# Other residues of the tiles' addresses in an fp32r attention and channel-mix kernel

### Which function is being tuned?

```python
xn = _layernorm(x, axis=-1)
x = x + attn(xn, Wk, bk, Wq, bq, Wv, bv) + ffn(xn, W_r, W_k, W_v, mu_r, mu_k)

# attn: q, k, v are x @ W.T + b
scores = jnp.einsum('bqd,bkd->bqk', q, k) * d ** (-0.5)        # causal mask, softmax
return jnp.einsum('bqk,bkd->bqd', attn, v)

# ffn: x_prev is x moved down by one row
xr = mu_r * x + (1.0 - mu_r) * x_prev
xk = mu_k * x + (1.0 - mu_k) * x_prev
r = jax.nn.sigmoid(jnp.einsum('btc,dc->btd', xr, W_r))
k_act = jnp.square(jax.nn.relu(jnp.einsum('btc,dc->btd', xk, W_k)))
out = r * jnp.einsum('btc,dc->btd', k_act, W_v)
```

### Which lines change?

Fillers are resized and three are added, so that some tiles move by a part of 512 bytes; no instruction is added, removed or reordered. Sizes are in floats of 4 bytes. By the fillers the residues modulo 512 become:

| tiles | before | after |
|---|---|---|
| x (high, low, first), unsplit mixes and the rows before | 288 | 160 |
| split mixes | 288 | 288 |
| t (high, low) | 288 | 160 |
| v | 480 | 480 |
| probabilities, squared keys, gates | 288 | 288 |
| weight product `m` | 32 | 416 |
| keys' weight `kf` | 32 | 32 |
| weights `v`, `r`, `vf` | 480 | 480 |

The tiles from v to the gates lie 512 bytes further on than before, and the high and low parts of `m`, and of `kf`, now lie next to each other (2048 bytes apart instead of 4096).

```diff
-        sb("filler_a", [P, 40])
+        sb("filler_a", [P, 8])
         x_hi, x_lo = sb("x_hi", [P, NC, S], F32R), sb("x_lo", [P, NC, S], F32R)
         x_first, t_first = sb("x_first", [P, NC, P]), sb("t_first", [P, NC, P])
 
         prevk, prevr = sb("prevk", [P, NC, S]), sb("prevr", [P, NC, S])
         mixk, mixr = sb("mixk", [P, NC, S]), sb("mixr", [P, NC, S])
+        sb("filler_m", [P, 32])
         mixk_hi, mixk_lo = sb("mixk_hi", [P, NC, S], F32R), sb("mixk_lo", [P, NC, S], F32R)
         mixr_hi, mixr_lo = sb("mixr_hi", [P, NC, S], F32R), sb("mixr_lo", [P, NC, S], F32R)
+        sb("filler_t", [P, 96])
         t_hi, t_lo = sb("t_hi", [P, NC, S], F32R), sb("t_lo", [P, NC, S], F32R)
-        sb("filler_b", [P, 48])
+        sb("filler_b", [P, 80])
...
-        sb("filler_d", [P, 40])
+        sb("filler_d", [P, 8])
         w_hi, w_lo = {}, {}
-        for names in (("m", "kf"), ("v", "r", "vf")):
+        for names in (("m",), ("kf",), ("v", "r", "vf")):
             w_hi.update({n: sb(f"w_hi_{n}", [P, NC, D], F32R) for n in names})
             w_lo.update({n: sb(f"w_lo_{n}", [P, NC, D], F32R) for n in names})
             if "m" in names:
-                sb("filler_e", [P, 112])
+                sb("filler_e", [P, 32])
+            elif "kf" in names:
+                sb("filler_f", [P, 112])
```

### What did one profiled run look like?

One profiled execution on the slowest core, in us unless ns is written; L12 is line 12 of the kernel. 1 busy time (PEld: TensorE's weight loads), 2 busy tenths in 40 slices (PEclk: granted clock), 3 DMA queues, 4 the chain that ended last, 5 costly groups with the idle time before them and its releaser, 6 DMA issues.

```text
span 357.7 us, 7106 instructions
## 1 busy us (share of the span) xinstructions
PE 352.3 (99%) x2446; PEld 329.9 (92%) x2446; DVE 307.3 (86%) x673; ACT 270.1 (76%) x608; POOL 209.2 (58%) x174
## 2 busy tenths in 40 slices
PE   8899999999999999999999999999999999999996
PEld 6788999999999999999999999999999999999996
DVE  3798989899898989989898998989899898687855
ACT  4799779596877959687795968779596886958650
POOL 5045928386582848648284864828476482747551
PEclk9999999999999999999999999999999999999999
DMA  8514656584664668575565755656673644746003
GB/s 264 166 43 123 149 154 176 179 186 126 153 190 134 176 190 175 137 160 161 160 176 183 167 143 135 182 166 172 188 154 98 146 147 127 174 130 135 0 2 117
DMA packets 130291, 53.15 MB, mean 149 GB/s; under 512 B 108618, under 2 KB 126544, under 8 KB 130256
## 3 DMA queue, kind: packets, MB, share of 16 engines
q1 hardware_dynamic: 129552, 52.18, 55.3%
q10 hardware_dynamic: 544, 0.52, 0.4%
q0 software_dynamic: 160, 0.01, 0.0%
HBM read 27.14 MB, written 25.56 MB: 147 GB/s over the span
## 4 chain that ended last, share of the span: by engine, by line
PE 92%; DVE 5%; POOL 1%; issue 1%; ACT 0%; DVEq 0%; POOLq 0%
PE psum L285 29%; PE psum L287 29%; PE psum L286 29%; PE psum L335 2%; PE psum L388 2%; DVE stats L623 1%; POOL act_lo L862 1%; DVE x_lo L643 1%; DVE neg_max L723 1%; DVE mixk L650 0%; DVE mixr L654 0%; DVE v_lo L669 0%; DVE t_lo L663 0%; PE psum L412 0%; POOL act L858 0%
## 5 line engine op out<-in xcount | busy, mean ns | idle before, releaser
L847 POOL TENSOR_TENSOR x_all<-x_all,gate 128x512 f32<-128x512 f32 x30 | 38.6, 1306 | 94.2 <-DVE x_all L741 94.2
L574 ACT ACTIVATE probs<-psum,neg_max 128x512 f32<-128x512 f32 (+1 forms) x64 | 33.5, 526 | 36.5 <-DVE neg_max L723 36.5
L829 POOL TENSOR_TENSOR mixk_lo<-mixk,mixk_hi 128x1024 fp32r<-128x1024 f32 x16 | 38.5, 2404 | 20.5 <-ACT mixk_hi L526 20.5
L285 PE MATMUL psum<-v_hi,pT_hi 128*128 128x256 f32 x160 | 45.6, 285 | 0.0
L286 PE MATMUL psum<-v_lo,pT_hi 128*128 128x256 f32 x160 | 44.3, 277 | 0.0
L287 PE MATMUL psum<-v_hi,pT_lo 128*128 128x256 f32 x160 | 44.3, 277 | 0.0
L862 POOL TENSOR_TENSOR act_lo<-act,act_hi 128x512 fp32r<-128x512 f32 x31 | 39.6, 1297 | 0.0
L829 POOL TENSOR_TENSOR mixr_lo<-mixr,mixr_hi 128x1024 fp32r<-128x1024 f32 x16 | 38.3, 2395 | 1.0 <-ACT mixr_hi L526 1.0
L285 PE MATMUL psum<-w_hi_vf,act_hi 128*128 128x256 f32 x128 | 36.1, 282 | 0.1
L858 POOL TENSOR_TENSOR act<-relu 128x512 f32<-128x512 f32 x32 | 32.7, 1041 | 5.8 <-ACT relu L581 5.8
L285 PE MATMUL psum<-w_hi_r,mixr_hi 128*128 128x256 f32 x128 | 36.1, 282 | 0.0
(11 more groups left out here) (117 smaller groups left out, 1258.6 us busy)
## 6 DMA issues: line engine op xcount, KB each, us to landing
prob_rows<-probs SPq DMA_DIRECT2D x15, 640.0 KB, 2.9
raw_w<-prob_rows SPq DMA_DIRECT2D x60, 160.0 KB, 4.3
x_all<-in_L_attn_x SPq DMA_DIRECT2D x15, 512.0 KB, 4.6
out<-x_all SPq DMA_DIRECT2D x15, 512.0 KB, 4.3
xn_rows<-xn SPq DMA_DIRECT2D x14, 512.0 KB, 2.6
raw_qk<-xn_rows SPq DMA_DIRECT2D x56, 128.0 KB, 3.3
x_all<-in_L_attn_x SPq DMA_DIRECT2D x2, 256.0 KB, 3.8
out<-x_all SPq DMA_DIRECT2D x4, 128.0 KB, 1.7
```

The costliest lines, as they stand in the source:

```text
L285: nc.tensor.matmul(dst, s_hi, m_hi, start=(n == 0), stop=False)
L574: nc.scalar.activation(probs[:, PROB_AT[i]:PROB_AT[i] + (i + 1) * P], score_tile(i, (i + 1) * P), ACT.Exp, bias=neg_max[:, i:i + 1], accum ...
L829: nc.gpsimd.tensor_tensor(lo[:, :, :], whole[:, :, :], f32(hi[:, :, :]), ALU.subtract).then_inc(lo_ready, 1)
L847: nc.gpsimd.tensor_tensor(x_all[:, b % SLOTS, two, :], x_all[:, b % SLOTS, two, :], gate[b % 2][:, two, :], ALU.add).then_inc(y_ready, 1)
```

### What were the times without the change?

| what | value |
|---|---|
| median of 3 runs | 359.27 us (358.6 to 359.57) |
| the profiled execution: its own time, its span | 359.44 us, 357.7 us |
| TensorE busy | 352.3 us (99%), 2446 matmuls |
| VectorE, ScalarE, GpSimd busy | 86%, 76%, 58% |
| granted TensorE clock, mean | 1.00 (2.4 GHz) |

### What did the forecast say?

The prediction took TensorE to bound the kernel, through the pace of its matmuls. Its one term, a small gain in v, gave 359.27 - 0.35 = 358.9 us, range 356.8 to 361.2 us.

### What happened to the run time?

New time over old: 1.0014, so close to no change.

The kernel after the change takes 359.37 us (median of 22 runs, 358.91 to 360.14), the kernel before, run beside it, 358.7 us (22 runs, 358.29 to 359.62): a ratio of 1.0014, 95% interval 1.0007 to 1.002. The time hardly moves, but it moves clear of the noise, and to the slower side.

A forecast was written before the change was run, and what follows sets the result against it.

The forecast's parts named there:

- TensorE bounds the kernel: Whole kernel: TensorE busy 99% of the span, 92% of the chain; the change acts only through the pace of matmuls.
- Equal residues go with unequal paces: Gates and v at 118 ns a matmul, attention at 114, all at 288 and 480; some 4 ns available in v.
- Only v gets a new pair of residues: Projection to v: 160 and 480 replace 288 and 480, distance 192 to 320; other stages keep their residues or distances.
- A small gain in v: Projection to v: pace improves by a fifth of the 4.4 ns a matmul, 0.35 us less, 358.9 us in all.
- The way to the other side: In v, x's weight load at 160 meets moving reads at 480 worse: 4.4 ns lost on 384 matmuls, 361.0 us; slower 0.26.

### Why the time hardly moved, and moved the other way

The main cause of the outcome: two stages of TensorE changed places between two paces, and nearly cancelled. The attention went from 3.50 to 3.62 us a sequence, the output of the channel mix from 2.83 to 2.72 us; the scores added 0.025, t 0.010, and the keys gave back 0.015. Together that is +0.03 us a sequence. From the first keys to the last, 15 sequences, the traces differ by 0.6 us, in agreement with a ratio of 1.0014.

- *TensorE bounds the kernel, and the change can act only through the pace of its matmuls.* Right. TensorE is busy 99% of the span before and after, and the stages of TensorE account for the difference.
- *Equal residues go with unequal paces, so the residue isn't all that sets the pace.* Right, and the most useful sentence: the stages with 256 columns run at 113 or at 118 ns a matmul. Both paces were in the trace before, 4 ns apart, and the change dealt them out anew.
- *Only v gets a new pair of residues, so only v can change; the attention, the channel mix, the keys and the gates stay.* This is the step that failed. It took the pace of a stage for a property of its own operands. v kept 2.83 us; of the stages that were to stay, the attention went to 3.62 us and the channel mix to 2.72 us. With all residues changed, but the operands of attention and channel mix at their addresses of before, they still changed to 3.62 and 2.72 us; with all of them moved by 512 bytes and no residue changed, nothing changed (ratio 0.9994).
- *A small gain in v, a fifth of 4.4 ns on 384 matmuls, 0.35 us.* It came to nothing: v took 2.83 us before and after. The 4 ns were there to be had, but not by v's own residues: with only the weights `m` and `kf` moved, v ran at 114 ns a matmul. That the time still came out within the range, and nearly unchanged, is luck: two changes of some 1.5 us and more, which the prediction had at nothing, nearly cancelled, and the sign was wrong.
- *The way to the other side, v losing 4.4 ns a matmul.* The loss did come at 4 ns a matmul, but in the attention: 0.118 us on 30 matmuls.

What sets the pace of the attention is how it is entered. Moving the two small operands of the four matmuls ahead of it from 288 to 160, with x shifted by a multiple of 512 and all else in place, made the attention slow (3.62 us a sequence, 360.19 us in all, ratio 1.0037). Putting them back in the changed kernel, and the unsplit mixes with them, made it fast again (3.50 us, 357.68 us, ratio 0.9958). In all eight kernels of this study the attention takes 3.62 us with these two tiles at 160, in four of them, and 3.50 us with them at 288, in the other four. So the loss of this change hangs on those two tiles.

The gain in the channel mix goes with the stages ahead of it, t and v. In every kernel where the load of the low x in v took 188 ns, the channel mix ran at 113 ns a matmul, and where it took 192 ns, at 118. The same five kernels are those in which the product `m`, or x and t together, or all of them had a new residue, and in them t took longer too, 2.73 to 2.79 us in place of 2.72. That is an accompaniment, seen in all eight traces, and no cause is shown within it. The simplest rule for it, that one moved tile decides, was tried and fell: with only the weights moved the channel mix was fast, and with all but the weights moved it was fast too. The first of these two runs is the best of all (356.97 us, ratio 0.9947), as v, with nothing of its own moved, ran at 114 ns, and the attention wasn't touched; it paid 0.056 us a sequence in t. The second is the slowest (360.77 us, ratio 1.0055): t took 0.072 us more a sequence, and the attention was slow.

VectorE's longer operation (158 to 1043 ns) doesn't explain the two stages. It took 1048 ns in the kernel in which the attention was back at 3.50 us, 970 ns in the one with a slow attention and the channel mix still at 2.83 us, and 157 ns in the one with the weights alone moved, whose channel mix was fast.

Open: what is handed from stage to stage, and why a load takes 4 ns more in one state than in the other. No run here separates the reads of weights from those of moving operands. In the slowest kernel the traces differ by 1.4 us from the first keys to the last, at the lower end of the interval of its measured 2.0 us, which begins at 1.4; the rest is not explained.

### What carries over to other kernels?

When a kernel runs at TensorE's pace, compare the distances between starts stage by stage, not the total alone: a change of 0.1% here hid one of +1.8 and one of -1.5 us, and taking back the half that lost, by putting two small tiles where they were, gave 0.4% against the kernel before. The pace of a stage can be handed down from the few matmuls ahead of it, so an operand's placement should be tried tile by tile, the small tiles at the seams included, and the stages behind it looked at. A distance between two operands that already gives the best pace (t at 227 ns for 512 columns) is not to be broken in passing.

### What did the runs show of the hardware?

- Matmuls of 256 columns, each with its own weight load, in the gates, v, the channel mix and the attention run at the full granted clock (1.00, 2.4 GHz) at one of two steady paces, 113 or 118 ns, with equal instructions and equal residues. A run of them settles within a few matmuls and then keeps its pace to the end of the stage, and as a rule the same one in every sequence: the attention before took 3.50 us in each of 15 sequences. The Trainium skill's page "TensorE: Matmul & The Clock Gate", section "Back-to-back issue gap", says that the spacing in such a stream is set by both the matmul and the load. The traces agree in part: in the attention and the channel mix the load of the low part is 3 to 4 ns longer at the slower pace, but v after the change kept 118 ns with the shorter load. By the formula in that section of the Trainium skill for an isolated gap one would estimate 256 / 2.4 + 2.5 = 109 ns, which no stage here reaches.
- Where an operand lies can change the pace of TensorE in the stage behind the one that reads it: 3.50 and 3.62 us for the same 30 matmuls. The Trainium skill's page "SBUF — State Buffer", section "Who interferes with whom", counts the reads of moving operands and of weights as two independent ports and names only the pair that VectorE and GpSimd share as a source of contention. By that rule alone, moving the two small operands of the four matmuls ahead of the attention from 288 to 160 would have changed nothing; measured, it cost 1.3 us (ratio 1.0037). The measurement decides; that the two reads get in each other's way is not shown.
- A stage with 512 columns that follows a fast stage begins a little slower: the keys take 2.735 us behind an attention at 113 ns and 2.720 behind one at 118, the scores 3.15 to 3.16 behind a fast channel mix and 3.137 behind a slow one. A part of what a fast stage gains is given back there.
